# A new order of the last attention unit and the first twelve expert steps on all engines, with gate and up products apart

**Profile.** One profiled execution on the slowest core, in us unless ns is written; L12 is line 12 of the kernel. 1 busy time (PEld: TensorE's weight loads), 2 busy tenths in 40 slices (PEclk: granted clock), 3 DMA queues, 4 the chain that ended last, 5 costly groups with the idle time before them and its releaser, 6 DMA issues. The chain is left out here.

```text
span 553.0 us, 9311 instructions
## 1 busy us (share of the span) xinstructions
PE 504.4 (91%) x3352; PEld 452.8 (82%) x3352; DVE 416.0 (75%) x756; ACT 363.3 (66%) x810; POOL 355.3 (64%) x283
## 2 busy tenths in 40 slices
PE   4776999999999999999999999868699899999993
PEld 1355888898888888888887888767689899999993
DVE  1949889898889888889899898777666534544557
ACT  3898678988878878878877879957214244433220
POOL 2735889975989975989969898858325344322001
PEclk9897899999999999999999999989869999999999
DMA  8500012010012010010031001001000004100002
GB/s 277 197 1 1 0 39 78 1 40 1 1 39 77 1 40 1 2 39 1 2 115 57 1 2 51 8 1 57 2 1 0 2 1 115 58 1 1 1 1 76
DMA packets 16254, 19.21 MB, mean 35 GB/s; under 512 B 2249, under 2 KB 12625, under 8 KB 16209
## 3 DMA queue, kind: packets, MB, share of 16 engines
q1 hardware_dynamic: 15104, 16.00, 9.3%
q10 hardware_dynamic: 1104, 2.62, 1.2%
HBM read 17.57 MB, written 1.05 MB: 34 GB/s over the span
## 5 line engine op out<-in xcount | busy, mean ns | idle before, releaser
L1371 POOL TENSOR_TENSOR y_m<-y_m,hb 128x512 f32<-128x512 f32 x64 | 102.9, 1608 | 29.2 <-DVE hb L985 28.2
L980 DVE TENSOR_TENSOR_SCAN hb<-dA,hb 128x512 f32<-128x512 f32 x63 | 92.5, 1468 | 2.0
L1362 POOL TENSOR_TENSOR pT<-pT,causal 128x256 f32<-128x256 f32 x64 | 59.5, 936 | 10.4 <-ACT pT L688 10.2
L255 PE MATMUL bank<-xhl,wkq 128*128 128x256 f32 x208 | 61.0, 293 | 3.0 <-DVE qk L1124 3.0
L700 ACT ACTIVATE dA<-delta,a_cur 128x255 f32<-128x255 f32 x126 | 58.6, 532 | 4.4 <-DVE a_cur L960 4.4
L256 PE MATMUL bank<-xhl,wkq 128*128 128x256 f32 x208 | 60.3, 290 | 0.0
L257 PE MATMUL bank<-xhl,wkq 128*128 128x256 f32 x208 | 60.2, 290 | 0.0
L255 PE MATMUL bank<-wkq,xhl 128*128 128x512 f32 x128 | 56.3, 440 | 4.3 <-POOL wkq L1376 4.0
L743 ACT ACTIVATE wv<-qk 128x512 fp32r<-128x512 f32 x32 | 20.2, 632 | 60.6 <-DVE qk L1124 60.6
L1349 POOL TENSOR_TENSOR rs<-ss,mhalf 128x16 f32<-128x16 f32 x16 | 46.6, 2913 | 17.8 <-DVE ss L897 17.5
L257 PE MATMUL bank<-wkq,xhl 128*128 128x512 f32 x128 | 51.2, 400 | 0.0
(11 more groups left out here) (182 smaller groups left out, 1677.3 us busy)
## 6 DMA issues: line engine op xcount, KB each, us to landing
wraw<-in_experts SPq DMA_DIRECT2D x8, 768.0 KB, 4.8
wraw<-in_wkqv SPq DMA_DIRECT2D x9, 512.0 KB, 3.4
wo_raw<-in_woT SPq DMA_DIRECT2D x4, 512.0 KB, 4.2
wraw<-in_wkqv ACTq DMA_DIRECT2D x3, 512.0 KB, 9.1
y_acc<-in_x SPq DMA_DIRECT2D x1, 1024.0 KB, 8.5
out<-xn SPq DMA_DIRECT2D x4, 256.0 KB, 2.1
o_s<-in_xT ACTq DMA_DIRECT2D x1, 512.0 KB, 4.9
qT<-in_xT ACTq DMA_DIRECT2D x1, 512.0 KB, 6.5
```

The costliest lines, as they stand in the source:

```text
L255: pe.matmul(dst, s[HI], m[HI], start=n == 0, stop=False)
L980: dve.tensor_tensor_scan(h, a.rearrange("p c t -> p (c t)"), h, 0.0, ALU.mult, ALU.add).then_inc(s_scan, 1)
L1362: pool.tensor_tensor(d, d, bcast(causal[:, :].rearrange("p (o t) -> p o t", o=1), [P, 2, P]), ALU.mult).then_inc(s_masked, 1)
L1371: pool.tensor_tensor(y, y, hb[:, j % 2], ALU.add).then_inc(s_ysum, 1)
```

**Timings so far.**

- time, median of 3 runs: 554.29 us (552.67 to 554.3)
- profiled execution: time, span: 554.77 us, 553.0 us
- TensorE busy: 504.4 us, 91% of the span
- VectorE busy: 416.0 us, 75%
- ScalarE busy: 363.3 us, 66%
- GpSimd busy: 355.3 us, 64%

**Task.**

```python
# attention: 16 heads of 128, causal
q, k, v = (heads(x @ w.T) for w in (wq, wk, wv))
q, k = rope(rmsnorm(q)), rope(rmsnorm(k))
attn = softmax(where(causal, 50 * tanh(q @ k.T * scale / 50), -inf))
x = layernorm(x + merge(attn @ v) @ wo.T)
# state-space layer over ctx (width 128, 256 channels, 16 states), gated by x
u = silu(conv(in_proj(ctx)) + conv_b); dt, Bm, Cm = split(x_proj(u))
delta = softplus(dt_proj(dt) + dt_proj_b)
state = state * exp(delta * A) + delta * u * Bm        # over the positions
y = (sum_n state * Cm + D * u) * silu(x)
x = layernorm(x + y)
# experts: 8, the two best of each position, all computed and weighted
h = silu(x @ wi_0[e]) * (x @ wi_1[e])
x = layernorm(x + sum_e combine_w[..., e] * (h @ wo[e]))
```

**Modification.** Products, copies and sums stay as they are; their order changes. In the last unit and behind it the gate and up products of a step are issued as single calls between other work, on TensorE up to `hidden(11, 1)`; the three other engines' streams are reordered to match, and the second norm of batch 1 comes earlier. The gate of batch 1 (`gate(1)`, `gate_y(1)`) moves into the unit before, where `turn_x2(0)` comes behind the output projection. The last of GpSimd's sums of that unit moves into the last one. VectorE's high copies of experts 0 and 1 are issued in thirds between other work. ScalarE copies expert 3 behind step 11 instead of step 10.

TensorE, as a diff:

```diff
             pe.wait_ge(s_copied, (U + 1) * NF + (5 + t))
             turn_q(U + 1, t, n0 + Q_TURN + t, proj)
     spread(U, i, u, 3)
+    pe.wait_ge(s_evac, evacs + (Q_TURN + 1))
+    project_out(U, i, u, n0 + Y_TURN)
     if not after2:
         pe.wait_ge(s_tanh, U * 4 + 4)
         turn_x2(0)
-    pe.wait_ge(s_evac, evacs + (Q_TURN + 1))
-    project_out(U, i, u, n0 + Y_TURN)
 def last_unit(i, u):
...
         unit(U // B, U % B, U < GROUPS * B - 2)
     last_unit(LAST, B - 1)
-    def both(S):
-        hidden(S, 0)
-        hidden(S, 1)
-    pe.wait_ge(s_yadd, GROUPS * B + 1)
-    both(3)
-    down(2)
-    pe.wait_ge(s_route[0], 1)
-    turn_gated(2)
-    both(4)
-    down(3)
-    turn_x2(2)
-    both(5)
-    pe.wait_ge(s_x2hi, 3)
-    turn_gated(3)
-    down(4)
-    both(6)
-    turn_x2(3)
-    down(5)
-    logits(1)
-    for S in range(7, len(STEPS)):
-        both(S)
+    for S in range(EARLY, len(STEPS) + 1):
+        if S == EARLY:
+            down(S - 2)
+        if S < len(STEPS):
+            hidden(S, 0)
+            hidden(S, 1)
         down(S - 1)
-    down(len(STEPS) - 1)
 @block.scalar
```

ScalarE:

```diff
     ahead(1)
     if not after2:
         expert_high(2)
+        gate(1)
     if u == B - 1:
         act.wait_ge(s_cur, i + 2)
     decay(U + 1, (u + 1) % B, 0)
...
     unit(U // B, U % B, U < GROUPS * B - 2)
 last_unit(LAST, B - 1)
-made_room = {10: 3, 12: 4, 14: 5, 17: 6, 21: 7}
-for S in range(7, len(STEPS)):
+made_room = {12: 4, 14: 5, 17: 6, 21: 7}
+for S in range(EARLY, len(STEPS)):
     silu(S)
     high(S)
     if S in made_room:
```

VectorE:

```diff
     dve.tensor_tensor(c, o1, r2, ALU.add).then_inc(done, 1)
     yield
-ROUTED = 17
-def expert_high(e):
-    dve.wait_ge(s_eraw[e], 16)
-    dve.wait_ge(s_copied, (LAST * B) * NF)
-    for m in range(3):
-        dve.tensor_copy(expert(e, HI, m), wf_raw[e][:, m * KD * D:(m + 1) * KD * D]).then_inc(s_ehi, 1)
+ROUTED, ROUTER_GAP = 17, 12
+def expert_high(e, m):
+    if m == 0:
+        dve.wait_ge(s_eraw[e], 16)
+        dve.wait_ge(s_copied, (LAST * B) * NF)
+    dve.tensor_copy(expert(e, HI, m), wf_raw[e][:, m * KD * D:(m + 1) * KD * D]).then_inc(s_ehi, 1)
...
         split_high(i + 1, K)
     if i < LAST and u == 2:
         split_high(i + 1, V)
-    if U == LAST * B - 1:
-        expert_high(0)
-    if U == LAST * B:
-        expert_high(1)
+    if U in (LAST * B - 1, LAST * B):
+        expert_high(U - LAST * B + 1, 0)
     ahead(3)
     invert_z(U, 1)
     norm_o(U, 1)
     run(x1, 1)
     if i < LAST and u == 1:
         split_high(i + 1, Q)
+    if U in (LAST * B - 1, LAST * B):
+        expert_high(U - LAST * B + 1, 1)
     scan_in(U, u, 1)
     scan(U, 1)
     invert_z(U, 2)
     norm_o(U, 2)
     scan_out(U, 1)
+    if U in (LAST * B - 1, LAST * B):
+        expert_high(U - LAST * B + 1, 2)
     invert_z(U, 3)
     norm_o(U, 3)
     run(x2, 1)
...
 last_unit(LAST, B - 1, x1, x2, [router(0), router(1)])
 x3 = [layer_norm(xn, b, s_c[b], 0, s_fin) for b in range(B)]
-for S in range(7, len(STEPS)):
+add_out(EARLY - 2)
+for S in range(EARLY, len(STEPS)):
     make_h(S)
-    if S >= EARLY:
-        low(S)
+    low(S)
     add_out(S - 1)
     done = STEPS[S - 1]
     if done[0] == E - 1:
```

GpSimd:

```diff
         pool.memset(dA_last[:, :, 0:1], 0.0).then_inc(s_first, 1)
     if ending and u == 2:
         deviations(0, s_b[0], 1)
+        low_expert(2, 0)
     sum_y(U, u, 2)
-    sum_y(U, u, 3)
+    if ending and u == 2:
+        low_expert(2, 1)
+        gate_y(1)
+    else:
+        sum_y(U, u, 3)
     if ending and u == 1:
         gate_y(0)
...
 last_unit(LAST, B - 1)
 for S in range(7, EARLY):
     low(S)
-    if S == 10:
-        for m in range(3):
-            low_expert(3, m)
-for e in range(4, E):
+for e in range(3, E):
     for m in range(3):
         low_expert(e, m)
 for b in range(B):
```

More of the change, by code:

```diff
@@ L497, in last_unit @@
                 scores(U, 1)
+                scores(U, 2)
                 hidden(0, 0)
-                scores(U, 2)
+                pe.wait_ge(s_tanh, U * 4 + 3)
+                turn_gated(1)
+                scores(U, 3)
                 values(U, u, 0)
-                hidden(0, 1)
-                scores(U, 3)
-                spread(U, i, u, 1)
                 pe.wait_ge(s_yadd, U + 1)
                 hidden(1, 0)
+                spread(U, i, u, 1)
                 values(U, u, 1)
+                hidden(0, 1)
+                values(U, u, 2)
                 hidden(1, 1)
-                values(U, u, 2)
+                turn_x2(1)
+                hidden(2, 0)
                 values(U, u, 3)
[L510 to L513, removed]
+                logits(0)
                 pe.wait_ge(s_h, 2)
@@ L517, in last_unit @@
                 hidden(2, 1)
-                spread(U, i, u, 3)
+                spread(U, i, u, 2)
                 pe.wait_ge(s_tanh, U * 4 + 4)
                 down(0)
+                pe.wait_ge(s_route[0], 1)
+                turn_gated(2)
+                project_out(U, i, u, n0 + 2)
                 down(1)
-                project_out(U, i, u, n0 + 2)
-                turn_x2(1)
-                logits(0)
+                pe.wait_ge(s_yadd, U + 2)
+                hidden(3, 0)
+                spread(U, i, u, 3)
+                hidden(4, 0)
+                hidden(3, 1)
+                turn_x2(2)
+                hidden(4, 1)
+                down(2)
+                hidden(5, 0)
+                hidden(5, 1)
+                hidden(6, 0)
+                down(3)
+                hidden(6, 1)
+                down(4)
+                hidden(7, 0)
+                pe.wait_ge(s_x2hi, 3)
+                turn_gated(3)
+                down(5)
+                down(6)
+                hidden(8, 0)
+                hidden(7, 1)
+                turn_x2(3)
+                hidden(8, 1)
+                logits(1)
+                hidden(9, 0)
+                down(7)
+                hidden(9, 1)
+                hidden(10, 0)
+                hidden(10, 1)
+                down(8)
+                hidden(11, 0)
+                hidden(11, 1)
+                down(9)
             pe.wait_ge(s_z, 1)
@@ L793, in last_unit @@
                 U, n0, count = i * B + u, TURNS * u, (i * B + u) * TURNS + FIRST
-                for h in range(3):
-                    softcap(U, u, h)
-                    exps(U, h)
+                softcap(U, u, 0)
+                softcap(U, u, 1)
+                exps(U, 0)
+                softcap(U, u, 2)
+                exps(U, 1)
+                exps(U, 2)
                 decay(U, u, 1)
@@ L801, in last_unit @@
                 decay(U, u, 3)
-                gate(1)
                 silu(0)
-                gate(2)
                 silu(1)
                 high(0)
+                copy_x2(1)
+                gate(2)
+                silu(2)
                 high(1)
-                silu(2)
                 for t in range(NT):
                     copy_turned(oT[:, HI], t, n0 + t, count + t)
+                gap_tanh(0)
                 high(2)
-                copy_x2(1)
-                gap_tanh(0)
                 silu(3)
+                silu(4)
+                copy_x2(2)
                 high(3)
+                high(4)
+                silu(5)
                 gate(3)
[L817 to L820, removed]
+                silu(6)
                 high(5)
-                silu(6)
                 high(6)
+                silu(7)
+                silu(8)
                 copy_x2(3)
+                high(7)
+                high(8)
+                silu(9)
                 gap_tanh(1)
+                silu(10)
+                high(9)
+                high(10)
+                silu(11)
+                high(11)
+                expert_high(3)
             act.wait_ge(s_fcur, 1)
@@ L1218, in last_unit @@
                 U = i * B + u
+                def normed(h):
+                    invert_z(U, h)
+                    norm_o(U, h)
                 scan_in(U, u, 0)
-                run(x1[2], 1)
[L1221 to L1227, removed]
+                run(x1[2], 3)
+                scan(U, 0)
+                run(x2[1], 1)
@@ L1228, in last_unit @@
+                scan_out(U, 0)
+                normed(0)
+                run(x2[1], 3)
+                normed(1)
+                scan_in(U, u, 1)
+                run(x2[1], 1)
+                make_h(0)
+                normed(2)
+                run(x1[2], 1)
                 scan(U, 1)
-                invert_z(U, 1)
-                norm_o(U, 1)
+                make_h(1)
+                normed(3)
                 scan_out(U, 1)
-                run(x1[2], 1)
-                invert_z(U, 2)
@@ L1234, in last_unit @@
-                norm_o(U, 2)
+                run(router[0], ROUTER_GAP)
+                low_os(U, u, 0)
                 scan_in(U, u, 2)
+                make_h(2)
                 scan(U, 2)
-                invert_z(U, 3)
-                norm_o(U, 3)
-                make_h(0)
                 scan_out(U, 2)
```

(52 more changed lines are left out.)

**After the run.** Faster: a run takes 3.0% less time than it did.

The new kernel takes 536.6 us, median of 4 runs (535.25 to 539.94), against 554.29 us; the ratio is 0.970 with an interval of 0.965 to 0.974. The profiled execution has a time of 535.25 us and a span of 533.5 us. The page after, engines and slices (only TensorE's, its clock and VectorE's).

A forecast was written before the change was run, and what follows sets the result against it. TensorE was taken to bound the kernel. From 554.3 us, 9.4 us of gap and clock gain came off and 1.5 us for a wait at expert 3 was added: 546.4, say 546 us, range 539 to 554 us.

The forecast's parts named there:

- new wait: At the seam to expert 3: its split comes 4.2 us behind step 11's products, with 2.8 us of filler; about 1.5 us lost.
- The chains themselves keep their lengths, so I take half: Around the last unit: chains over the other engines stay as long, so 9.4 us of at most 18.8 us is gained.
- five windows: TensorE around the last unit, 355 to 370 and 380 to 420 us: 12.7 us idle, 6.1 us of low clock.
- The ceiling of 18.8 us: Most that TensorE could gain around the last unit: 12.7 us idle plus 6.1 us of low clock.
- the four durations of the sum: Seam to expert 3: GpSimd and ScalarE pieces of 0.6, 1.3 and 1.3 us, VectorE's step 11 product about 0.8 us.
- The feared slowdown: VectorE, waiting for batch 1's gated transposes, holds up heads and scans by 5 us, old gaps stay: 559 us; slower 0.15.

**Why the prediction missed.**

The forecast was a gain of 9.4 us from TensorE's gaps less 1.5 us for a new wait, 546 us, with 539 us as the low edge. It came to 536.6 us.

**The direction and the bounding engine were right.** TensorE's queue sets the end: behind the down product of step 11 both kernels take the same 92.1 us, so all that is gained before it moves the end.

**The step that failed: "The chains themselves keep their lengths, so I take half".** TensorE's losses in five windows, 12.7 us idle and 6.1 us of low clock, were halved by rule of thumb. Over the last unit and the first twelve steps, 596 matmuls in both kernels, the time fell from 89.5 to 75.9 us, 13.6 us: idle from 10.5 to 3.65 us, busy from 79.0 to 72.25 us because the granted clock rose from 0.92 to 1.00. So TensorE had lost 17.2 us there, and 2.2 us of that are left beside 1.4 us of the new wait. And the chain did not keep its length. From batch 1's gated transposes to the first router's logits it took 20.7 us before and takes 10.3 us now. Of the difference 9.4 us lie ahead of the second norm's first sum, which on VectorE had stood behind other work, with a wait of 4.77 us for TensorE in it. It also begins 9.9 us earlier, so that the logits come 14.6 us after the last unit's first scores instead of 34.9 us. The waits for second norms, step product and router input then vanish instead of halving. So does the low clock, in the three traces that have this order behind the last unit's first scores.

**The main cause of the gain is this new order in the last unit and the first twelve steps, and it has two parts.** It gives 13.6 of the 19.5 us between the two profiled spans. With gate and up products put together again, and nothing else, the kernel took 543.16 us and that stretch 82.6 us, 6.7 us more. With batch 1's gate, second norm and first router put back at their late places, the products still apart, it took 543.79 us and 82.5 us, 6.6 us more. The products apart give TensorE work to lay between the heads, and ahead of the second router's logits, where 3.0 of the 6.7 us stand. The early norm makes the router ready before that work runs out; with it late, batch 2's norm comes late behind the router, which is 4.4 of the 6.6 us. Both undone in one kernel wasn't tried; that the two add up to the whole is not shown.

**The ceiling of 18.8 us was too low.** It left out a clock of 0.89 from 355 to 370 us, 1.1 us, two waits for second norms, 0.6 and 1.7 us, between 420 and 440 us, and the 2.1 us that the units with the expert copies gave. The two profiled spans lie 19.5 us apart.

**The clock was counted as if it could be had alone.** In the kernel before, with the three longest gaps filled by matmuls that nobody reads, the clock from 388 to 406 us rose from 0.81 to 1.00, and yet the time fell only from 553.7 to 551.47 us. The kernel's own matmuls took 4.9 us less in that stretch, but 3.1 us of this went into longer gaps; TensorE then waited 1.8 us for a weighted sum that stands behind the first router. The low clock gave back its full 6.7 us only where the chains came earlier as well.

**A term was left out: the expert copies in thirds.** In one piece, 1.9 us long, they held up the heads' normalisation on VectorE, for which TensorE waited 0.9 us in these units. With the copies whole the new kernel took 538.25 us, within the spread of its own times (535.25 to 539.94 us), but in the traces the two units that hold them were 1.1 and 1.0 us longer, as long as before.

**The swap in unit 14, the one before the last, was part of "half" and had no price of its own.** With the transposes of batch 0 ahead of the output projection again the kernel took 538.15 us, and a wait of 1.2 us for the second norm was back in that unit. Its 3.3 us pause for the scan stays in the new kernel.

**The new wait had the right size, in part by luck.** 1.5 us were forecast at the seam to expert 3, since its split stands behind step 11's low part on GpSimd; TensorE stands there for 1.43 us. But the four durations of the sum, 0.6, 1.3, 1.3 and 0.8 us, make 4.0 and not 4.2 us, which would have left 1.2 us. And a wait was missing in it: the high part of step 11 stood 0.75 us behind VectorE's product (0.69 us) until TensorE's down product of step 9 had freed its buffer.

**The feared slowdown didn't come.** VectorE, which now waits for batch 1's transposes among the heads, did not hold TensorE up: the last unit's waits for second norms are gone, and that for its output fell from 2.1 to 1.7 us.

**What to carry to other kernels.**

Where an engine starves between long chains, ask how early a chain can begin, and not only how much filler there is: work that is started before the engine runs out can remove a wait wholly. And a chain is as long as the orders it passes through: a step that stands on its engine behind other work that waits lengthens it (20.7 us here, 10.3 us without). Count a low clock as recoverable only if the waits that replace it, once the engine runs ahead, are off the path. And split long copies on an engine that also sits in a short chain: two of 1.9 us in thirds were worth 2.1 us here.

**What the runs showed of the hardware.**

The same pause may or may not cost the clock. In unit 14, the one before the last, TensorE stands still for 3.26 us in the new kernel and for 3.27 us in the one whose expert copies are in one piece again; TensorE's order behind the pause is the same. The 8 us behind it in the new kernel, at the full 2.4 GHz:

```profile
362.00:370.00 8.00, 7.75 (x59) 7.37 (x59) 7.86 (x13) 7.48 (x17) 7.12 (x6) 1.00 0.01 2
```

And 2 us of them in the other, at 1.2 GHz:

```profile
364.00:366.00 2.00, 2.00 (x11) 2.00 (x11) 1.97 (x3) 1.98 (x3) 2.00 (x2) 0.50 0.00 0
```

The unit took 23.9 and 25.5 us, a difference of 1.6 us with the same order in it. Two more traces with this TensorE order have the same pause, 3.26 us, and took 25.5 and 26.5 us at mean clocks of 0.93 and 0.87: those of the new kernel with gate and up products together again, and with batch 1's norm late again. The profiled execution of the new kernel was its fastest (535.25 us against a median of 536.6 us), so the spans, 19.5 us apart, tell a little more than the medians, 17.7 us apart. The Trainium skill (TensorE: Matmul & The Clock Gate, Part 1: The HAM clock gate (the "warmup" mystery)) states that an idle array stands at 1.2 GHz and that the monitor that decides it runs free of the kernel, so that the moment of the rise to 2.4 GHz varies from run to run. The traces agree that the moment varies, here that of the fall, with 1.00 and 0.50 behind equal pauses.
